# Attention with four of nine tiles of P transposed by SyncE's transfers, and the other five evicted by VectorE and ScalarE in turn

## What was changed

For each step SyncE issues one transposing transfer that writes the last four tiles of P, transposed, from SBUF to SBUF; TensorE transposes only the first five, and one engine evicts these, VectorE in even steps and ScalarE in odd ones. P and its transpose have six buffers each instead of three and two, O is computed six steps behind the scores instead of four, and it has two PSUM banks (the sixth, which held the four tiles, is free for it). The loads of V, Q and x in attention move from SyncE's queue to ScalarE's. The core of the diff:

```diff
+PVLAG = 6
+V_BACK_AT = {8: 0, 24: 1, 56: 2}
+X_BACK_AT = {62: 4, 66: 5, 72: 0, 80: 1, 104: 2, 112: 3}
...
+    prob_at = [RW[:, 2176 + 1152 * i:2176 + 1152 * (i + 1)] for i in range(6)]
+    pT_at = ([RW[:, 13952 + 1152 * i:13952 + 1152 * (i + 1)] for i in range(2)]
+             + [stg[:, 1152 * i:1152 * (i + 1)] for i in range(3)] + [sqb[:, 0:1152]])
...
+    def evac_by_act(n):
+        return n % 2 == 1
...
 SyncE
-            for c in range(3):
-                e.dma_start(out=RA[:, VBASE[c]:VBASE[c] + 8192], in_=vhbm[c]).then_inc(v_back[c], 16)
...
+            for n in range(NSTEP):
+                e.wait_ge(p_out, n + 1)
+                if n >= 6:
+                    e.wait_ge(pv_mm, n - 5)
+                e.dma_start_transpose(out=pT(n)[:, 640:1152].rearrange("p (l q) -> p l q", q=128),
+                                      in_=prob(n)[:, 640:1152]).then_inc(p_T[n % 6], 16)
...
 TensorE
-            for i in range(NSTEP + 4):
+            for i in range(NSTEP + PVLAG):
...
-                n = i - 4
+                n = i - PVLAG
...
-                    e.wait_ge(t5_out, n + 1)
-                    e.wait_ge(t6_out, n + 1)
+                    nv, na = evac_count(n)
+                    e.wait_ge(tv_out, nv)
+                    if na:
+                        e.wait_ge(ta_out, na)
+                    e.wait_ge(p_T[n % 6], 16 * (n // 6 + 1))
...
-                    if n % 4 == 0 and n >= 4:
-                        e.wait_ge(o_out, n // 4)
+                    if n % 4 == 0 and n >= 8:
+                        e.wait_ge(o_out, n // 4 - 1)
+                    o = 3072 + 512 * (n // 4 % 2) + 128 * (n % 4)
...
-                    for l in range(9):
-                        if l == 0 and n >= 1:
-                            e.wait_ge(t5_out, n)
-                        if l == 5 and n >= 1:
-                            e.wait_ge(t6_out, n)
...
+                    for l in range(5):
+                        m = e.transpose(psb[:, 5120 + 128 * l:5248 + 128 * l], prob(n)[:, 128 * l:128 * (l + 1)], ident[:])
+                    m.then_inc(t_pe, 1)
...
 ScalarE
-                if 0 <= n < NSTEP:
-                    e.wait_ge(t6_pe, n + 1)
-                    if n >= 2:
-                        e.wait_ge(pv_mm, n - 1)
-                    e.copy(pT(n)[:, 640:1152], bankb(6, 512)).then_inc(t6_out, 1)
+                if 0 <= n < NSTEP and evac_by_act(n):
+                    e.wait_ge(t_pe, n + 1)
+                    if n >= 6:
+                        e.wait_ge(pv_mm, n - 5)
+                    e.copy(pT(n)[:, 0:640], bankb(5, 640)).then_inc(ta_out, 1)
                 if i < NSTEP:
                     e.wait_ge(s_max, i + 1)
-                    if i >= 3:
-                        e.wait_ge(t6_pe, i - 2)
+                    if i >= 6:
+                        m = i - 6
+                        e.wait_ge(t_pe, m + 1)
+                        e.wait_ge(p_T[m % 6], 16 * (m // 6 + 1))
...
+                if i in V_BACK_AT:
+                    c = V_BACK_AT[i]
+                    if c == 0:
+                        e.wait_ge(pj_mm, END)
+                    e.dma_start(out=RA[:, VBASE[c]:VBASE[c] + 8192], in_=vhbm[c]).then_inc(v_back[c], 16)
...
 VectorE
-                if 0 <= n:
-                    e.wait_ge(t5_pe, n + 1)
-                    if n >= 2:
-                        e.wait_ge(pv_mm, n - 1)
-                    e.tensor_copy(out=pT(n)[:, 0:640], in_=bankb(5, 640)).then_inc(t5_out, 1)
+                if 0 <= n and not evac_by_act(n):
+                    e.wait_ge(t_pe, n + 1)
+                    if n >= 6:
+                        e.wait_ge(pv_mm, n - 5)
+                    e.tensor_copy(out=pT(n)[:, 0:640], in_=bankb(5, 640)).then_inc(tv_out, 1)
```

More of the change, by code:

```diff
@@ L184, in build_nc, with evac_count @@
     sqb = sq.bitcast(BF16)
+    prob_at = [RW[:, 2176 + 1152 * i:2176 + 1152 * (i + 1)] for i in range(6)]
+    pT_at = ([RW[:, 13952 + 1152 * i:13952 + 1152 * (i + 1)] for i in range(2)]
+             + [stg[:, 1152 * i:1152 * (i + 1)] for i in range(3)] + [sqb[:, 0:1152]])
     def prob(n):
-        if n % 3 == 2:
-            return sqb[:, 0:1152]
-        return RW[:, 13952 + 1152 * (n % 3):13952 + 1152 * (n % 3 + 1)]
+        return prob_at[n % 6]
     def pT(n):
-        return stg[:, 1152 * (n % 2):1152 * (n % 2 + 1)]
+        return pT_at[n % 6]
+    def evac_by_act(n):
+        return n % 2 == 1
+    def evac_count(n):
+        return (n + 2) // 2, (n + 1) // 2
     VBASE = [0, 8192, 24576]
@@ L245, in build_nc @@
     s_mm, s_max, p_exp, p_rcp, p_out = (sem(n) for n in ("s_mm", "s_max", "p_exp", "p_rcp", "p_out"))
-    t5_pe, t6_pe, t5_out, t6_out, pv_mm, o_out = (sem(n) for n in ("t5_pe", "t6_pe", "t5_out", "t6_out", "pv_mm", "o_out"))
+    t_pe, tv_out, ta_out, pv_mm, o_out = (sem(n) for n in ("t_pe", "tv_out", "ta_out", "pv_mm", "o_out"))
+    p_T = [sem(f"p_T{i}") for i in range(6)]
     wo_in = [sem(f"wo_in{i}") for i in range(4)]
@@ L315, in _ @@
                         in_=bass.AP(qhbm.tensor, 4 * 131072, [[1024, 128], [131072, 4], [1, 1024]])).then_inc(q_back[0], 16)
[L316 to L319, removed]
-            for c in range(3):
-                e.dma_start(out=RA[:, VBASE[c]:VBASE[c] + 8192], in_=vhbm[c]).then_inc(v_back[c], 16)
[L322 to L330, removed]
+            for n in range(NSTEP):
[4 more added lines that the diff above has]
+                                      in_=prob(n)[:, 640:1152]).then_inc(p_T[n % 6], 16)
+            e.wait_ge(pv_mm, NSTEP)
             for i in range(2):
@@ L518, in _ @@
                     h = HEADS[p]
-                    e.wait_ge(t5_out, n + 1)
-                    e.wait_ge(t6_out, n + 1)
+                    nv, na = evac_count(n)
[3 more added lines that the diff above has]
+                    e.wait_ge(p_T[n % 6], 16 * (n // 6 + 1))
                     if n in (32, 64, 96):
                         e.wait_ge(v_back[n // 32 - 1], 16)
-                    if n % 4 == 0 and n >= 4:
-                        e.wait_ge(o_out, n // 4)
+                    if n % 4 == 0 and n >= 8:
+                        e.wait_ge(o_out, n // 4 - 1)
+                    o = 3072 + 512 * (n // 4 % 2) + 128 * (n % 4)
                     for l in range(9):
-                        m = e.matmul(ps[:, 3584 + 128 * (n % 4):3584 + 128 * (n % 4 + 1)], vtile(h, j + l),
+                        m = e.matmul(ps[:, o:o + 128], vtile(h, j + l),
                                      pT(n)[:, 128 * l:128 * (l + 1)], start=(l == 0), stop=(l == 8))
@@ L533, in _ @@
                     e.wait_ge(p_out, n + 1)
-                    for l in range(9):
-                        if l == 0 and n >= 1:
-                            e.wait_ge(t5_out, n)
-                        if l == 5 and n >= 1:
-                            e.wait_ge(t6_out, n)
[L539 to L543, removed]
+                    if n >= 1:
+                        nv, na = evac_count(n - 1)
+                        e.wait_ge(tv_out, nv)
+                        if na:
+                            e.wait_ge(ta_out, na)
+                    for l in range(5):
+                        m = e.transpose(psb[:, 5120 + 128 * l:5248 + 128 * l], prob(n)[:, 128 * l:128 * (l + 1)], ident[:])
+                    m.then_inc(t_pe, 1)
                 if NSTEP <= i < NSTEP + 3:
@@ L672, in _, with x_load @@
                     rms_root(2 + n, sqs(n), 1.0 / 2048.0, RMS_EPS)
-            for i in range(NSTEP + 4):
-                n = i - 3
-                if 0 <= n < NSTEP:
-                    e.wait_ge(t6_pe, n + 1)
-                    if n >= 2:
-                        e.wait_ge(pv_mm, n - 1)
-                    e.copy(pT(n)[:, 640:1152], bankb(6, 512)).then_inc(t6_out, 1)
+            def x_load(j):
+                e.dma_start(out=x2(j, 0, 2048), in_=x_d[1024 + 128 * j:1152 + 128 * j, :]).then_inc(xr_in[j], 16)
+            for i in range(4):
+                e.wait_ge(v0_spill[i], 16 * 4)
+                e.wait_ge(v_spill[i], 16 * 8)
+            for i in range(NSTEP + PVLAG + 2):
+                n = i - 3
+                if 0 <= n < NSTEP and evac_by_act(n):
[3 more added lines that the diff above has]
+                    e.copy(pT(n)[:, 0:640], bankb(5, 640)).then_inc(ta_out, 1)
                 if i < NSTEP:
                     e.wait_ge(s_max, i + 1)
-                    if i >= 3:
-                        e.wait_ge(t6_pe, i - 2)
+                    if i >= 6:
+                        m = i - 6
+                        e.wait_ge(t_pe, m + 1)
+                        e.wait_ge(p_T[m % 6], 16 * (m // 6 + 1))
                     if i >= 4:
@@ L689, in _ @@
                                  accum_out=rowsum[:, i % 4:i % 4 + 1]).then_inc(p_exp, 1)
[L690 to L694, removed]
+                n = i - PVLAG - 1
+                if n >= 0 and n % 4 == 3:
+                    qd = n // 4
+                    e.wait_ge(pv_mm, n + 1)
```

(14 more changed lines are left out.)

## What the kernel has to compute

```python
x = x + _L0_attn_ref(_layernorm(x), Wqkv, q_norm_w, k_norm_w, Wo)
x = x + _L0_ffn_ref(_layernorm(x), weight, rram_variation)

def _L0_attn_ref(hidden_states, Wqkv, q_norm_w, k_norm_w, Wo):
    q, k, v = jnp.split(hidden_states @ Wqkv, 3, axis=-1)
    # rmsnorm of q and k, 16 heads of 128, rope
    mask = (q_idx >= k_idx) & (q_idx - k_idx <= WINDOW - 1)      # WINDOW = 1024
    scores = jnp.einsum('bqhd,bkhd->bhqk', q, k) * scale
    scores = jnp.where(mask[None, None, :, :], scores, -jnp.inf)
    probs = jax.nn.softmax(scores, axis=-1)
    o = jnp.einsum('bhqk,bkhd->bqhd', probs, v).reshape(b, s, h)
    return o @ Wo

def _L0_ffn_ref(x, weight, rram_variation):
    x_q = ternary_quantize(x, 0.33, 0.5)
    w_rram = ternary_quantize(weight, 0.2, 0.6) + rram_variation
    return jnp.einsum('bsd,od->bso', x_q, w_rram)
```

## Where the time went without the edit

| what | before |
|---|---|
| time, median of 3 runs | 1138.89 us |
| the profiled execution: its own time | 1138.88 us |
| the profiled execution: span of the slowest core (core 5) | 1137.3 us |
| spans of the 8 cores | 1121.3 to 1137.3 us |
| granted TensorE clock, mean of the span | 0.991 to 0.995 of full speed |
| busy: TensorE / VectorE / ScalarE / GpSimd | 93% / 65% / 41% / 18% |
| DMA queue of SyncE (hardware) | 104.46 MB, 28.7% of 16 engines' span |
| DMA queue of GpSimd (software) | 35.66 MB, 19.2% of 16 engines' span |

### Profiler output for the unedited kernel

How to read it: one execution, slowest core, us unless ns; L and a number is a source line. 1 busy time by engine, 2 the same in 40 slices (tenths; PEclk the granted TensorE clock), 3 DMA queues, 4 the chain that set the end, 5 groups by cost and what they waited for, 6 DMA issues and landing times.

```text
span 1137.3 us, 21070 instructions; the slowest of 8 cores (1121.3 to 1137.3 us)
## 1 busy us (share of the span) xinstructions
PE 1062.7 (93%) x7084; PEld 568.1 (50%) x7084; DVE 736.0 (65%) x1286; ACT 469.4 (41%) x753; POOL 199.7 (18%) x212
## 2 busy tenths in 40 slices
PE   1898999999999979799999799999999999999998
PEld 1454444444444434344444577777767644444443
DVE  2782444678888757378882788888888656663111
ACT  2683333333333323121111799898898711110000
POOL 0011000000000000000000455656566500000000
PEclk9998999999999989999999999999999999999999
DMA  9888678845766897815101800504235260005221
GB/s 191 278 288 175 136 185 193 170 92 148 213 160 192 199 215 195 188 37 112 37 30 37 289 10 26 113 15 113 39 94 94 40 222 1 1 1 213 77 81 74
DMA packets 39880, 141.46 MB, mean 124 GB/s; under 512 B 4960, under 2 KB 9056, under 8 KB 35552
## 3 DMA queue, kind: packets, MB, share of 16 engines
q1 hardware_dynamic: 29792, 104.46, 28.7%
q0 software_dynamic: 9984, 35.66, 19.2%
HBM read 147.44 MB, written 26.21 MB: 153 GB/s over the span
## 4 chain that ended last, share of the span: by engine, by line
PE 77%; DMA 9%; issue 6%; ACT 4%; DVE 3%; POOL 0%; ACTq 0%; DVEq 0%; SPq 0%; POOLq 0%
PE ps L413 26%; PE ps L404 16%; PE ps L591 10%; PE ps L506 10%; PE ps L526 4%; DMA RW<-wqkv 4%; PE ps L540 3%; PE ps L485 3%; DMA RC<-rrT 2%; PE ps L488 2%; DVE RW L845 2%; DMA vhbm<-stg 2%; ACT RC L694 1%; PE ps L435 1%; ACT RW L688 1%
## 5 line engine op out<-in xcount | busy, mean ns | idle before, releaser
L413 PE MATMUL ps<-RA,RW 128*128 128x512 bf16 x1536 | 337.3, 383 | 10.1 <-ACT sq L657 7.0
L413 PEld LDWEIGHTS ps<-RA,RW 128*128 128x128 bf16 x1536 | 151.2, 99 | 195.7 <-issue 17.9
L404 PE MATMUL ps<-RW,RA 128*128 128x512 bf16 x1024 | 227.7, 383 | 0.0
L845 DVE TENSOR_SCALAR_CACHE_REDUCE RW<-ps 128x1152 f32<-128x1152 f32 x128 | 172.7, 1349 | 28.6 <-PE ps L494 24.9
L404 PEld LDWEIGHTS ps<-RW,RA 128*128 128x128 bf16 x1024 | 100.5, 99 | 120.0 <-issue 4.7
L374 POOL TENSOR_SCALAR RW<-RW,rinv 128x1152 bf16<-128x1152 bf16 x86 | 105.2, 1223 | 184.7 <-DVE rinv L859 184.1
L506 PE MATMUL ps<-RB,RC 128*128 128x512 bf16 x512 | 112.3, 379 | 0.0
L688 ACT ACTIVATE RW<-RW,negm 128x1152 bf16<-128x1152 f32 x86 | 108.5, 1261 | 0.0
L787 DVE TENSOR_TENSOR ps<-ps,sq 128x512 f32<-128x512 f32 x90 | 62.6, 696 | 65.7 <-ACT sq L657 65.6
L654 ACT ACTIVATE RB<-ps,qkw_s 128x512 bf16<-128x512 f32 x64 | 44.0, 687 | 124.0 <-PE ps L413 117.1
L355 POOL DMA_DIRECT2D RW<-wqkv x48 | 25.9, 556 | 390.0 <-PE ps L413 322.1
(11 more groups left out here) (90 smaller groups left out, 1226.7 us busy)
## 6 DMA issues: line engine op xcount, KB each, us to landing
RW<-wqkv POOLq DMA_DIRECT2D x48, 512.0 KB, 14.5
RB<-x_all SPq DMA_DIRECT2D x16, 1024.0 KB, 7.3
RB<-wfT SPq DMA_DIRECT2D x24, 512.0 KB, 5.0
RB<-rrT SPq DMA_DIRECT2D x24, 512.0 KB, 6.8
ffhbm<-stg SPq DMA_DIRECT2D x16, 512.0 KB, 8.1
RA<-x_all SPq DMA_DIRECT2D x8, 1024.0 KB, 9.1
RB<-wo POOLq DMA_DIRECT2D x16, 512.0 KB, 5.2
y<-sq SPq DMA_DIRECT2D x32, 256.0 KB, 2.5
```

The lines of the kernel that those rows point to most:

```text
L404: m = e.matmul(bank(g % 3), xlnT(d, 128 * t, 128), wslot(b)[:, 512 * d:512 * (d + 1)], start=(d == 0), stop=(d == 15))
L413: m = e.matmul(bank(g % 3), wslot(b)[:, 512 * d + 128 * hh:512 * d + 128 * (hh + 1)], xlnT(d, tok, 512), start=(d == 0), stop=(d == 15))
L845: e.tensor_scalar(out=sm(i), in0=scores(i), scalar1=-1.0, scalar2=None, op0=ALU.mult, op1=ALU.min, accum_out=negm[:, i % 4:i % 4 + 1]).the ...
```

## A guess before measuring

TensorE's in-order queue and the loops through it bound attention's step: 2.11 - 1.96 = 0.15 us saved, 19 us over 128 steps, less about 3 us for uneven steps and drain, so 1139 - 16 = 1123 us, range 1112 to 1168.

## Timing with the edit

The edit cost 2.2% of the run time.

The kernel became slower. Its time is 1169.49 us (median of 5 runs) against 1139.13 us before; the ratio is 1.0223, with a 95% interval of 1.0193 to 1.0253. Two of the five runs were disturbed on a die; the ratio rests on the other three (1163.11 to 1169.49 us). The profiled execution took 1163.74 us, with a span of 1162.2 us on its slowest core.

What follows compares the result with a forecast made beforehand.

Steps and rivals of the forecast that it cites:

- the step is held by TensorE's queue and the loops through it: Attention: no engine is full in a 2.11 us step; TensorE's in-order queue and its loops bound it.
- 4 of 9 transposes and one eviction a step fall away: Attention: TensorE loses at most 0.30 us a step; ScalarE or VectorE in turn loses its eviction.
- the transfer is hidden: Attention: a plain 128 KB transfer lands in 1.9 us, six buffers leave some 8 us; hidden if one per step.
- the step becomes 1.96 us: Attention: the untouched loop of scaling pass and last scores sets the step, 2.11 - 1.96 = 0.15 us less.
- the forecast gain: Attention: 19 us over 128 steps, less about 3 us for uneven steps and longer drain: 1139 - 16 = 1123 us.
- The way to the other side: Attention: transposing transfers in small pieces, sharing DMA engines with reloads, take 2.5 us a step: 50 us more; slower 0.27.

## Afterwards

### Why the prediction was wrong

The main cause of the measured outcome: SyncE's transposing transfers, of 512 pieces of 256 B each, land late beside the loads of V, Q, x and Wo that share the DMA engines with them, and where one lands later than the six buffers allow, the pipeline stops until it has. On the slowest core ScalarE's exponential stood for such transfers 13 times, for 26.3 us in all. Neither half does harm alone: with the loads cut to strips, and nothing else changed, the kernel took 1137.29 us; with the loads in full and all nine tiles of a step transposed by TensorE, in place of the transfers, 1141.77 us; with both, 1163 to 1169 us. With the transfers made plain and the loads in full it took 1141.06 us.

A step, below, is the work on one head and 128 query rows, and there are 128 of them; a long step is one over 2.6 us.

- **That the step is held by TensorE's queue and the loops through it, and that 4 of 9 transposes and one eviction a step fall away:** right. TensorE, VectorE and ScalarE were all busy for less time after the change, and moving the transposes within TensorE's queue changed the step (below).
- **That the transfer is hidden, since a plain one of 128 KB lands in 1.9 us and there are about 8 us to spare:** this is the step that failed and turned the sign. With the loads cut to strips, a transposing transfer lands in 2.4 to 2.5 us (median) and is hidden. Beside the loads 26 of the 128 took more than those 8 us on the slowest core, up to 19.1 us where a load of x and two of Wo followed each other, and 14 long steps, of 2.65 to 8.41 us, cost 31 us. The plain transfer was the wrong measure, on two counts. The same bytes as plain transfers in packets of 1 KB gave a ratio of 1.0009 to the kernel before, in 512 plain pieces of 256 B 1.0088, transposing 1.0223: so of the 2.1% between the first and the last, about 0.8 go to the smaller packets and about 1.35 to the transposing, its longer issue in SyncE's queue included.
- **That the step becomes 1.96 us, the loop of scaling pass and last scores:** too hopeful, and it would have cost the forecast gain by itself. All steps but the long ones went from 2.112 only to 2.091 us in the mean, which over 128 steps is 3 us and not 19. The 1.96 us that the prediction read was what every other step took already (1.97 us in the mean before, 1.98 after); it was the steps between them that had to shrink, and they went from 2.26 only to 2.23 us. There VectorE's eviction stands between two scaling passes and waits for transposes that TensorE does after the wide scores. With the loads cut, moving those transposes ahead took the mean step from 2.093 to 2.026 us and the time from 1137.29 to 1126.72 us, and most steps to 1.98 us: the loop was the floor, but the change alone didn't lead to it.
- **The way to the other side (transfers in small pieces beside the loads, 2.5 us a step, 1189 us):** the mechanism was the right one. Its size was less, since the loads fill only parts of attention: the mean step was 297.1 / 127 = 2.34 us. The prediction gave a slower kernel 0.27, though it had no measurement of the transfer's price.

The other parts of the change aren't the cause: with all nine tiles transposed by TensorE and the new buffers, the distance of six steps and the moved loads kept, the kernel took 1141.77 us, 0.17% over the kernel before.

What stays open: beside the loads, packets take longer and so do issues in SyncE's queue (up to 8.48 us, where 1.17 is usual). Which of them brings the other about was not separated. Issues of up to 3.28 us stand in the run with the loads cut too, where no engine waited for a transfer. Nor was it tried which of the loads do the harm, or whether moving the transposes ahead would speed up the kernel before by itself.

### What to carry to other kernels

Cost a transfer beside the traffic that it will meet, not alone, and count its packets: 128 KB that landed in 2.4 us alone took 2.5 to 8.6 us beside a single load of 512 KB, and 14 to 19 us in the stretch where three loads followed each other. When such a transfer feeds a pipeline, every buffer that it reads or fills is a wait that reaches back to the engines. And when work is taken off an in-order queue, ask what stands next in the queue and what that waits for: here only a second move, the transposes ahead of the wide scores, brought the step down, shown with the loads cut.

### What the runs showed of the hardware

- A packet of a transposing transfer took 18 ns of a DMA engine alone, and 101 ns in the mean beside a load of x and two of Wo; beside the same three loads one of a plain transfer in 256 B pieces took 19 ns. Beside a load of V (648 to 662 us of the run after; 652 to 666 us with plain pieces) it was 0.548 x 16 x 14 / 3264 = 38 ns against 0.285 x 16 x 14 / 3168 = 20 ns. The 101 ns are a mean of unlike packets: by the packet records of the trace the median 256 B packet took 18 ns there too, while 309 of 1792 took 0.1 to 1.3 us. None of the plain ones took over 72 ns.
- The Trainium skill says in "Advanced Engine Details and Errata", section X-Bar Transpose (TRN2), that transposing transfers are as fast as regular ones. Alone this case nearly agrees: 2.4 us to landing, against 2.2 to 2.3 us for 512 plain pieces and 1.9 to 2.0 us for plain packets of 1 KB. Beside other loads it doesn't: 16 to 19 us against 6.1 to 7.2 us for 512 plain pieces, beside the same three loads.
- The load suffers as well in such a stretch: 16.2 us for 512 KB of Wo beside transposing transfers, 7.5 us beside as many plain pieces of the same size. Over the whole run the two hardly differ (median 7.2 and 7.1 us).
- The issue of one transposing transfer held SyncE's queue for 1.17 us, that of a plain one in 512 pieces for 0.59 and of one in 128 packets for 0.46 us; the first rose to 8.48 us beside the loads, and to 3.28 us with them cut.
- The long steps cost a little more than their wait: in 888 to 906 us, with TensorE busy for 8.60 of 18 us, the granted clock fell to a mean of 0.74, a mix of its two levels, and five transposes took 0.74 us instead of 0.44.
